# One more probability buffer, one fewer buffer for the moving operand, and its load five tiles later, in a four-layer attention kernel

## Chip, core and metric

The kernel runs on one core of one Trainium2 chip. The metric is the device time of one execution in microseconds (us). The engines are TensorE (PE; its weight loads are shown as PEld), VectorE (DVE), ScalarE (ACT), GpSimd (POOL) and SyncE (SP), whose queue issues every DMA of this kernel.

## What is computed

Four attention layers run one after the other on an image batch x of shape (2, 48, 48, 192), each as x = x + conv(gn(x)), where gn is a group norm over 32 groups. One layer, shortened:

```python
qkv = (x.reshape(B, S, dim) @ qkv_w + qkv_b).reshape(B, S, 3, nh, hd)   # S = 2304, nh = 12, hd = 16
attn = jnp.einsum('bqc,bkc->bqk', q * scale, k)
rel_h = jnp.einsum('bhwc,hkc->bhwk', r_q, Rh)
rel_w = jnp.einsum('bhwc,wkc->bhwk', r_q, Rw)
attn = attn + rel_h[:, :, :, :, None] + rel_w[:, :, :, None, :]
attn = jax.nn.softmax(attn, axis=-1)
out = (attn @ v) ... @ proj_w + proj_b
```

## The kernel before

**Units and tiles.** A stage is one layer of one image (8 stages); a unit `u` is one head of a stage (12 to a stage, 96 in all). A unit has 18 tiles `t` of 128 keys against all 2304 queries. Tile `t` belongs to row group `c = t // 3` and column third `t % 3`. For each tile PE computes five score matmuls (L751, `work<-moving,keys`, four of 512 columns and one of 256), ACT takes the exponential of each (L536, `probs<-work`), and PE multiplies the finished tile with the values (`attend`, L830, 16 small matmuls). Between the scores PE also runs five `max` matmuls a tile (L760), whose results DVE reduces (L640); they are the running maxima of the queries, 14 tiles ahead for the next unit. `rel` items (L776, tiles 0 to 11) compute the position terms two units ahead.

**Order on PE.** It is written out: within tile `t` the steps `i` = 0 to 4 each run their planned items and then one score; step 5 runs `attend(tile - 1)`. Work of the next or the last stage is added to certain units at tiles 12 to 17: `fin` (the projection) at the second and third unit of a stage, `gn` at the fourth, `qk` at the fifth to seventh, `v` at the eighth and ninth. In 39 of the 95 passages from one unit to the next the ending unit carries none of these; they are called plain below.

**Buffers.** `probs` is a ring of RING = 2 tiles of 128 x 2304 floats. ACT writes tile T at `T % RING` once PE has attended tile T - RING:

```python
if i == 0 and tile >= RING:
    act.wait_ge(attended, tile - RING + 1)
```

`moving` holds the right-hand operand of the scores in SLOTS = 5 slots; the third `th` of unit `u` takes slot `(3 * u + th) % SLOTS`. A slot's 113 partitions are 64 of the queries (twice 32 rows, 576 KB), 32 of the column terms (288 KB), 16 of the row terms of group `c` (144 KB, replaced five times a unit by `row_load`) and one of the negated maxima (9 KB, `top_load`). `slot_load` issues the first three, 1008 KB, in three DMAs. A score's first matmul of a tile waits in PE's order for its slot (`slot_in`).

**SP's order.** SP goes through the tiles too. At tile `t` it waits until PE has finished the tile's scores, then issues `row_load` for tile `t + 3`, and then what is due: t = 3 `slot_load` of the next unit's third 0; 7 and 8 the keys; t = 10 `slot_load` of third 1; t = 12 the image of unit u + 3 (576 KB); t = 13 and 14 the store of the position terms of unit u + 2, high and low parts (864 KB each); t = 15 both `top_load` of thirds 0 and 1; t = 16 `slot_load` and `top_load` of third 2. At the first tile of a stage `x_load` brings in 1728 KB ahead of that tile's rows (and at each second stage the weights); one more comes at unit 92. In the `qk` units `qk_store(g)` follows at t = 14 to 17 and at t = 0 and 1 of the next (two DMAs of 192 KB each).

**The qk loop.** ACT writes a projected block (L558), POOL splits it in two (L490, L492), SP stores it. Two blocks fit: POOL's split of block k waits for the store of block k - 2, ACT's block k for the split of k - 2. ACT's queue is in order, so the exponentials stand behind a waiting block, and PE's scores behind them.

**At the start** the one-hot constants come through `probs[:, 0]` and `probs[:, 1]`, the position tables through `full`.

Of the kernel before, what the change touches and what calls it, by code (L numbers as in the profile page):

```python
# [12 lines left out]
LAYERS, IMAGES, SIDE, CH, HEADS = 4, 2, 48, 192, 12  # L13
# [7 lines left out]
UNITS = STAGES * HEADS  # L21
# [8 lines left out]
QT = N // P  # L30
MAXB = 5
QCOL = N // 8
RING = 2
BANKS = 3
K_ROWS = 113
TBW = 2 * SIDE
# [3 lines left out]
SB = len(SPLIT)  # L40
MSPLIT = SPLIT[-1:] + SPLIT[:-1]
MT_AT = 2
SLOTS = 5
VCOL = DH + 1
SEED = 1597463007.0

# [65 lines left out]
def build(nc, a):  # L112
# [3 lines left out]
    with ExitStack() as ctx:  # L116
        def sb(name, shape, dt=F32):
            return ctx.enter_context(nc.sbuf_tensor(name, shape, dt))

        def sem(name):  # L120
            return ctx.enter_context(nc.semaphore(name))
# [8 lines left out]

        probs = sb("probs", [P, RING, N])
        moving = sb("moving", [P, SLOTS, N], F32R)
        keys = sb("keys", [P, 2, N], F32R)
        hi = sb("hi", [P, 2, N], F32R)
        mkeys = sb("mkeys", [P, 2, N], F32R)
        full = sb("full", [P, N])
# [32 lines left out]


        c_keys, c_max = probs[:, 0, :], probs[:, 1, :]
        c_tab = full[:, 0:LAYERS * 2 * TBW].rearrange("p (l d k) -> p l d k", l=LAYERS, d=2)
        c_tabl = full[:, 1024:1024 + LAYERS * 2 * TBW].rearrange("p (l d k) -> p l d k", l=LAYERS, d=2)

        work = ctx.enter_context(nc.psum_tensor("work", [P, 8, 512], F32))
        sums, score, aux = work[:, 0:2, :], work[:, 2:2 + BANKS, :], work[:, 5:5 + BANKS, :]
# [14 lines left out]
        keys_in = [sem("keys_in_0"), sem("keys_in_1")]  # L191
        slot_in = [sem(f"slot_in_{k}") for k in range(SLOTS)]
        rel_hi_stored = sem("rel_hi_stored")
# [23 lines left out]
        def slot_of(u, third):  # L217

            use, slot = divmod(THIRDS * u + third, SLOTS)
            return slot, use  # L220
# [5 lines left out]
        def scored(tile):  # L226

            return place["score", tile, SB - 1] + 1
# [10 lines left out]
        def _(sp):  # L239
# [5 lines left out]
            def x_load(s):  # L245
                sp.dma_start(xb[:, :, :], x_of(s)).then_inc(x_in, 16)

            def x_store(s):

                sp.wait_ge(dve_read, place["fin", s, NB - 1, 1] + 1)  # L250
                dst = (x_dram if s + IMAGES < STAGES else a["out"])[:, (s % IMAGES) * N:(s % IMAGES + 1) * N]
                sp.dma_start(dst.rearrange("(t p) n -> p t n", t=2), xb[:, :, :]).then_inc(x_stored, 16)

            def weights(l):
                for dst, name in ((wqk[:, :, :], "wqk"), (wv[:, :, :], "wv"), (bqk[:, :], "bqk"), (bv[:, :], "bv")):
                    sp.dma_start(dst, a[name][l]).then_inc(w_in, 16)

            def proj_weights(l):
                for dst, name in ((wproj[:, :, :], "wproj"), (bproj[:, :], "bproj")):
                    sp.dma_start(dst, a[name][l]).then_inc(wp_in, 16)  # L260
# [23 lines left out]
            def fullq_load(u):  # L284
                if u:
                    sp.wait_ge(rel_lo_stored, 32 * u)
                for p in (48, 112):
                    sp.dma_start(full[p:p + DH, :], q_rows(u)[0::2]).then_inc(fullq_in, 16)
# [15 lines left out]
            def row_load(u, c, third):  # L304
                slot, _ = slot_of(u, third)
                sp.dma_start(moving[96:112, slot, :].bitcast(F32), rel_dram[u % 3, 16 * c:16 * c + 16, :])\
                  .then_inc(slot_in[slot], 16)

            def slot_load(u, third):

                slot, _ = slot_of(u, third)
                sp.dma_start(moving[0:64, slot, :].bitcast(F32), q_rows(u).unsqueeze(1).broadcast_to((32, 2, N)))\
                  .then_inc(slot_in[slot], 16)
                sp.dma_start(moving[64:96, slot, :].bitcast(F32),
                             rel_dram[u % 3, 2 * SIDE + 32 * third:2 * SIDE + 32 * third + 32, :])\
                  .then_inc(slot_in[slot], 16)
                row_load(u, 0, third)
# [12 lines left out]
            def den_load(u):  # L330
                sp.wait_ge(o_read, 2 * (u + 1))
                sp.dma_start(den[:, :], oraw[DH::32, :, :].rearrange("j s n -> j (s n)")).then_inc(den_in, 16)
# [59 lines left out]
            for u in range(-2, UNITS):  # L392
                s, j = divmod(u, HEADS) if u >= 0 else (-1, -1)
                if j == 0:
                    sp.wait_ge(for_dve, place["v", s, QT // 2 - 1] + 1)
                    x_load(s - 1 if s else 1)
                    if s % 2 and s + 1 < STAGES:
                        sp.wait_ge(dve_read, place["v", s, QT // 2 - 1] + 1)
                        weights((s + 1) // 2)
                if j == 5 and s % 2 == 0 and s:  # L400
                    sp.wait_ge(for_dve, place["fin", s - 1, NB - 1, 1] + 1)
                    sp.wait_ge(dve_read, place["fin", s - 1, NB - 1, 1] + 1)
                    proj_weights(s // 2)
                if j == 3 and s:
                    x_store(s - 1)
                if u == UNITS - 4:
                    sp.wait_ge(x_stored, 16 * (STAGES - 1))
                    x_load(STAGES - 1)
                for t in range(TILES):
                    if u >= 0:  # L410
                        sp.wait_ge(for_act, scored(TILES * u + t))
                    if u >= 0 and t + 3 < TILES:
                        row_load(u, (t + 3) // 3, t % 3)
                    if t == 1 and u >= 1:
                        den_load(u - 1)
                    if t == 2 and u >= -1 and u + 2 < UNITS:
                        fullq_load(u + 2)
                    if t == 3 and 0 <= u + 1 < UNITS:

                        sp.wait_ge(rel_hi_stored, 32 * (u + 2))  # L420
                        sp.wait_ge(rel_lo_stored, 32 * (u + 2))
                        slot_load(u + 1, 0)
                    if t == 7 and u >= 1 and u + 1 < UNITS:
                        keys_load(u + 1)
                    if t == 8 and u >= 0 and u + 2 < UNITS:
                        mkeys_load(u + 2)
                    if t == 5 and u >= 1:
                        rec_store(u - 1)
                    if t == 6 and u >= 1:
                        rden_load(u - 1)  # L430
                    if t == 9 and u >= 1:
                        ao_store(u - 1)
                    if t in (10, 14) and s >= 1 and j in (1, 2):
                        for g in (0, 1) if t == 10 else (2,):
                            ao_load(s - 1, 3 * (j - 1) + g)
                    if t == 12 and u + 3 < UNITS:
                        image_load(u + 3)
                    if t == 13 and u + 2 < UNITS:
                        sp.wait_ge(hi_ready, NB * (u + 3))
                        rel_store(u + 2, hi[:, (u + 2) % 2, :].bitcast(F32), 0, rel_hi_stored)  # L440
                    if t == 14 and u + 2 < UNITS:
                        sp.wait_ge(lo_ready, NB * (u + 3))
                        rel_store(u + 2, full[:, :], 1, rel_lo_stored)
                    if t == 10 and 0 <= u + 1 < UNITS:
                        slot_load(u + 1, 1)
                    if t == 15 and 0 <= u + 1 < UNITS:
                        top_load(u + 1, 0)
                        top_load(u + 1, 1)
                    if t == 16 and 0 <= u + 1 < UNITS:
                        slot_load(u + 1, 2)  # L450
                        top_load(u + 1, 2)
                    if s + 1 < STAGES and 4 <= j < 7 and t >= 14:
                        qk_store(s + 1, j - 4, t - 14)
                    if s + 1 < STAGES and 5 <= j < 8 and t < 2:
                        qk_store(s + 1, j - 5, t + 4)
# [56 lines left out]
        def _(act):  # L512
# [14 lines left out]
            def consume(item):  # L527
# [3 lines left out]
                if item[0] == "score":  # L531
                    _, tile, i = item
                    lo, up = SPLIT[i]
                    if i == 0 and tile >= RING:
                        act.wait_ge(attended, tile - RING + 1)
                    act.activation(probs[:, tile % RING, lo:up], bank[:, 0:up - lo], ACT.Exp).then_inc(act_read, 1)  # L536
                elif item[0] == "rel":
# [183 lines left out]
        def _(pe):  # L721
# [96 lines left out]
            def attend(tile):  # L818
# [8 lines left out]
                for part in range(2):  # L827
                    for j in range(4):
                        at = (2 * j + part) * QCOL
                        mm = pe.matmul(sums[32 * j:32 * j + VCOL, part, 0:QCOL], vall[:, b * QT + t, h, :],  # L830
                                       probs[:, tile % RING, at:at + QCOL], start=(t == 0), stop=(t == TILES - 1))
                mm.then_inc(attended, 1)
# [73 lines left out]
```

## Time and profile before

| | us |
|---|---|
| median of 3 runs | 7086.87 (7080.95 to 7095.24) |
| the profiled execution's own time | 7095.24 |
| its span, first to last instruction | 7093.5 |
| PE matmuls busy in it | 6890.3 (97%) |
| VectorE busy | 5483.7 (77%) |
| ScalarE busy | 4636.6 (65%) |
| DMA, share of 16 engines' span in the main queue | 63.7% |

The profile comes from one execution. Its time is the highest of the three, 8.4 us above the median. Busy PE time holds matmuls that wait in the array as well as working ones; what counts as a stall is the idle time in front of an instruction, with the event that ended it.

### The profile page before, as it was taken

Reading aid. Unit: us, or ns where it says so; the run is one execution under the profiler, and the core shown is the slowest. Engines: PE = TensorE matmul, PEld = TensorE weight load, DVE = VectorE, ACT = ScalarE, POOL = GpSimd, SP = SyncE. Lnnn points to the kernel's source line nnn. Section 1 sums busy time; section 2 is a strip of 40 time slices with the busy share of each in tenths; the row PEclk is TensorE's granted clock in tenths of the full one; section 3 lists DMA queues with packets and bytes.
Section 4 is the critical chain, followed back from the end, with each engine's and each line's share of the span. In section 5 each row is a group of like instructions: output and inputs, shape, how many; then the busy total and the mean of one; then the engine's idle time right before and its main releaser. Section 6 shows DMA issues by size and latency. Waiting matters only on the chain.

```text
span 7093.5 us, 139267 instructions
## 1 busy us (share of the span) xinstructions
PE 6890.3 (97%) x53600; PEld 4290.1 (60%) x53600; DVE 5483.7 (77%) x10165; ACT 4636.6 (65%) x10033; POOL 932.8 (13%) x967
## 2 busy tenths in 40 slices
PE   7999999999999999999999999999999999999998
PEld 4655666556665566656666566665666556666664
DVE  6887878778887787877888778787788877888883
ACT  2766666666666666666776667666667666666775
POOL 2112110120101101011101111011111011010110
PEclk8999999999999999999999999999999999999999
DMA  5666676666766657666676666666566665676673
GB/s 149 140 138 145 137 149 150 140 145 137 151 147 138 150 131 154 145 141 147 135 153 147 142 142 143 145 153 140 136 145 145 150 146 137 141 157 143 145 148 92
DMA packets 306018, 1013.72 MB, mean 143 GB/s; under 512 B 107152, under 2 KB 196688, under 8 KB 215632
## 3 DMA queue, kind: packets, MB, share of 16 engines
q1 hardware_dynamic: 305360, 1004.81, 63.7%
q8 instruction: 429, 7.03, 0.5%
q14 instruction: 229, 1.88, 0.1%
HBM read 745.26 MB, written 255.69 MB: 141 GB/s over the span
## 4 chain that ended last, share of the span: by engine, by line
PE 90%; DMA 4%; DVE 3%; SPq 1%; POOL 1%; issue 1%; ACT 1%; POOLq 0%; ACTq 0%; DVEq 0%
PE work L760 30%; PE work L751 26%; PE work L830 25%; PE work L776 4%; DMA moving<-rel_scratch 2%; DMA qk_scratch<-back 2%; PE work L814 2%; PE work L795 2%; DVE mpart L640 1%; PE work L803 1%; SPq L372 1%; PE work L782 0%; POOL back L492 0%; ACT back L558 0%; SPq L328 0%
## 5 line engine op out<-in xcount | busy, mean ns | idle before, releaser
L640 DVE TENSOR_REDUCE mpart<-work 128x1 f32<-128x512 f32 (+1 forms) x8640 | 5081.0, 632 | 1305.4 <-PE work L760 1288.0
L536 ACT ACTIVATE probs<-work 128x512 f32<-128x512 f32 (+1 forms) x8640 | 4034.5, 557 | 790.3 <-PE work L751 774.5
L751 PE MATMUL work<-moving,keys 113*128 113x512 f32 (+1 forms) x8640 | 3410.3, 396 | 94.6 <-ACT back L558 60.9
L760 PE MATMUL work<-mkeys,hi 128*128 128x512 f32 (+1 forms) x8640 | 3455.3, 401 | 31.5 <-DVEq L655 19.4
L760 PEld LDWEIGHTS work<-mkeys,hi 128*128 128x128 f32 x8640 | 1649.4, 191 | 1175.2 <-DVE mpart L640 841.4
L830 PE MATMUL work<-probs,vall 128*17 128x288 f32 x27648 | 2038.4, 413 | 0.0
L751 PEld LDWEIGHTS work<-moving,keys 113*128 113x128 f32 x8640 | 1645.1, 191 | 628.4 <-ACT probs L536 201.2
L830 PEld LDWEIGHTS work<-probs,vall 128*17 128x17 f32 x27648 | 640.6, 97 | 796.1 <-ACT probs L536 236.3
L477 POOL TENSOR_TENSOR full<-full,hi 128x384 f32<-128x384 f32 x576 | 580.5, 1008 | 1653.0 <-DVE hi L683 1653.0
L519 ACT ACTIVATE full<-work 48x384 f32<-48x384 f32 x576 | 279.3, 486 | 620.2 <-PE work L776 620.2
L524 ACT ACTIVATE full<-work 48x384 f32<-48x384 f32 x576 | 278.8, 484 | 586.2 <-PE work L776 586.2
L482 POOL TENSOR_TENSOR rden<-oraw,rden 128x576 f32<-128x576 f32 x96 | 136.4, 1420 | 3990.1 <-DMA rden<-inverse_scratch 3990.1
L776 PE MATMUL work<-image,tab 128*48 128x48 f32 (+1 forms) x6912 | 497.8, 215 | 5.7 <-DMA image<-qk_scratch 5.7
L776 PEld LDWEIGHTS work<-image,tab 128*48 128x48 f32 x6912 | 488.6, 125 | 6.2 <-issue 6.0
L558 ACT ACTIVATE back<-work,bqks,qkscale 128x384 f32<-128x384 f32 x144 | 96.8, 672 | 365.9 <-PE work L795 239.4
L795 PE MATMUL work<-xb,wqk 96*128 96x384 f32 x576 | 217.0, 502 | 11.9 <-DVE xb L631 6.8
L683 DVE CAST hi<-full 128x384 fp32r<-128x384 f32 x576 | 206.1, 358 | 10.0 <-ACT full L524 10.0
L814 PE MATMUL work<-back,wproj 96*96 96x384 f32 x384 | 140.5, 492 | 17.7 <-issue 16.2
L492 POOL TENSOR_TENSOR back<-back,split_hi 128x384 f32<-128x384 f32 x144 | 144.3, 1002 | 11.5
L795 PEld LDWEIGHTS work<-xb,wqk 96*128 96x128 f32 x576 | 104.6, 200 | 61.8 <-ACT back L558 11.4
L647 DVE SCALAR_TENSOR_TENSOR xb<-work,bproj,xb 96x384 f32<-96x384 f32 x96 | 58.9, 613 | 98.6 <-PE work L814 98.6
L490 POOL CAST split_hi<-back 128x384 fp32r<-128x384 f32 x144 | 72.6, 504 | 470.6 <-DMA qk_scratch<-back 358.0
(42 smaller groups left out, 633.2 us busy)
## 6 DMA issues: line engine op xcount, KB each, us to landing
moving<-rel_scratch SPq DMA_DIRECT2D x1728, 144.0 KB
moving<-qk_scratch SPq DMA_DIRECT2D x288, 576.0 KB
rel_scratch<-hi SPq DMA_DIRECT2D x192, 432.0 KB, 5.6
rel_scratch<-full SPq DMA_DIRECT2D x192, 432.0 KB, 5.6
moving<-rel_scratch SPq DMA_DIRECT2D x288, 288.0 KB
image<-qk_scratch SPq DMA_DIRECT2D x384, 144.0 KB, 4.0
keys<-qk_scratch SPq DMA_DIRECT2D x192, 288.0 KB, 4.9
qk_scratch<-split_hi SPq DMA_DIRECT2D x144, 192.0 KB, 2.4
```

The lines of the kernel that those rows point to most:

```text
L477: pool.tensor_tensor(full[:, cols], full[:, cols], hi[:, u % 2, cols].bitcast(F32), ALU.subtract)\
L519: act.activation(to, bank[0:SIDE, 0:BLK].rearrange("p (x n) -> p x n", x=NB), ACT.Copy)\
L524: act.activation(to, bank[0:SIDE, 0:BLK].rearrange("p (w h) -> p h w", w=8), ACT.Copy)\
L536: act.activation(probs[:, tile % RING, lo:up], bank[:, 0:up - lo], ACT.Exp).then_inc(act_read, 1)
L640: dve.tensor_reduce(mpart[:, u % 2, q, m:m + 1], bank[:, 0:MSPLIT[m][1] - MSPLIT[m][0]], AX.X, ALU.max)\
L683: dve.tensor_copy(hi[:, u % 2, cols], full[:, cols]).then_inc(hi_ready, 1)
L751: pe.matmul(bank[:, 0:up - lo], tile_of(keys[0:K_ROWS, u % 2, :], c, third), moving[0:K_ROWS, slot_of(u, third)[0], lo:up], start=True, st ...
L760: pe.matmul(bank[:, 0:up - lo], hi[:, u % 2, q * P:(q + 1) * P], mkeys[:, u % 2, lo:up], start=True, stop=True).then_inc(for_dve, 1)
L776: mm = pe.matmul(to, tab[:, layer, d, SIDE - 1 - at:2 * SIDE - 1 - at], query, start=True, stop=True)
L795: mm = pe.matmul(bank[:, 0:BLK], wqk[:, t, m * P:(m + 1) * P], xb[:, t, g * BLK:(g + 1) * BLK], start=(t == 0), stop=(t == 1))
L814: mm = pe.matmul(bank[0:HALF, 0:BLK], wproj[:, t, m * HALF:(m + 1) * HALF], aob[:, k % 2, t, :], start=(t == 0), stop=(t == 1))
L830: mm = pe.matmul(sums[32 * j:32 * j + VCOL, part, 0:QCOL], vall[:, b * QT + t, h, :], probs[:, tile % RING, at:at + QCOL], start=(t == 0), ...
```

## The change

RING goes from 2 to 3 and SLOTS from 5 to 4. The start's tables come through the new third probability buffer and no longer through `full`. `slot_load(u + 1, 1)` moves in SP's order from tile 10 to tile 15, where it stands ahead of the two `top_load`. With four slots third 1 of the next unit takes the slot of third 0 of this one, which is read until the scores of tile 15. The sum of the two buffers' sizes stays the same.

```diff
-RING = 2
+RING = 3
...
-SLOTS = 5
+SLOTS = 4
...
-        c_tab = full[:, 0:LAYERS * 2 * TBW].rearrange("p (l d k) -> p l d k", l=LAYERS, d=2)
-        c_tabl = full[:, 1024:1024 + LAYERS * 2 * TBW].rearrange("p (l d k) -> p l d k", l=LAYERS, d=2)
+        c_tab = probs[:, 2, 0:LAYERS * 2 * TBW].rearrange("p (l d k) -> p l d k", l=LAYERS, d=2)
+        c_tabl = probs[:, 2, 1024:1024 + LAYERS * 2 * TBW].rearrange("p (l d k) -> p l d k", l=LAYERS, d=2)
...
-                    if t == 10 and 0 <= u + 1 < UNITS:
+                    if t == 15 and 0 <= u + 1 < UNITS:
                         slot_load(u + 1, 1)
-                    if t == 15 and 0 <= u + 1 < UNITS:
                         top_load(u + 1, 0)
                         top_load(u + 1, 1)
```

## Rows read from the trace of the kernel before

**Rows 1.** Page: busy time by engine, and the chain that ended last.
```profile
PE 6890.3 (97%) x53600; PEld 4290.1 (60%) x53600; DVE 5483.7 (77%) x10165; ACT 4636.6 (65%) x10033; POOL 932.8 (13%) x967
...
PE 90%; DMA 4%; DVE 3%; SPq 1%; POOL 1%; issue 1%; ACT 1%; POOLq 0%; ACTq 0%; DVEq 0%
```

**Rows 2.** Waits of the whole span: total us, times, longest us.
```profile
ACT probs L536 <- PE work L751: 774.5, 616, 6.7
...
PEld work L830 <- ACT probs L536: 236.3, 945, 0.4
...
PE work L751 <- ACT back L558: 60.9, 21, 4.4
...
PE work L751 <- DMA moving<-rel_scratch: 28.7, 12, 6.3
```

**Rows 3.** Page, costliest groups: the attend matmuls (last column: idle before).
```profile
L830 PE MATMUL work<-probs,vall 128*17 128x288 f32 x27648 | 2038.4, 413 | 0.0
```

**Rows 4.** Timeline of SP, tiles 14 to 16 of unit 58: start, us, what.
```profile
4428.12 2.31 SPq L328 DMA_DIRECT2D rel_scratch<-full  x2
4431.18 2.42 SPq L323 DMA_DIRECT2D moving<-mrow  x2
4434.58 0.59 SPq L312 DMA_DIRECT2D moving<-qk_scratch  x1
...
4436.30 0.75 SPq L323 DMA_DIRECT2D moving<-mrow  x1
```

**Rows 5.** Windows, same unit: last columns PE clock, DMA share, GB/s.
```profile
4433.00:4434.00 1.00, 1.00 (x6) 0.81 (x5) 0.96 (x3) 1.00 (x3) 0.00 (x0) 1.00 0.70 181
4434.00:4436.00 2.00, 2.00 (x21) 0.98 (x20) 1.54 (x4) 1.17 (x3) 0.00 (x0) 1.00 0.22 66
4436.00:4440.00 4.00, 4.00 (x33) 2.64 (x32) 3.33 (x6) 2.76 (x7) 0.00 (x0) 1.00 1.07 245
4440.00:4442.00 2.00, 2.00 (x16) 1.31 (x18) 1.89 (x4) 2.00 (x6) 0.00 (x0) 1.00 0.07 4
```

**Rows 6.** Windows of 1 us before three other plain passages, where the DMA falls quiet.
```profile
4367.00:4368.00 1.00, 1.00 (x6) 0.79 (x5) 0.96 (x3) 1.00 (x3) 0.00 (x0) 1.00 0.47 123
...
5245.00:5246.00 1.00, 1.00 (x17) 0.35 (x16) 1.00 (x2) 0.67 (x2) 0.00 (x0) 1.00 0.32 104
...
6728.00:6729.00 1.00, 1.00 (x12) 0.70 (x5) 0.55 (x2) 0.12 (x1) 0.00 (x0) 1.00 0.41 113
```

**Rows 7.** First scores of the next unit at these four passages (first, last start).
```profile
L751 PE MATMUL work<-moving,keys x2: 394/429/464, 4439.4 to 4439.9; 113*128 113x512 f32 x2
...
L751 PE MATMUL work<-moving,keys x2: 394/429/464, 4373.4 to 4373.9; 113*128 113x512 f32 x2
...
L751 PE MATMUL work<-moving,keys x1: 460/460/460, 5249.9 to 5249.9; 113*128 113x512 f32 x1
...
L751 PE MATMUL work<-moving,keys x1: 464/464/464, 6732.0 to 6732.0; 113*128 113x512 f32 x1
```

**Rows 8.** Window with the highest rate seen in a slot load.
```profile
4370.00:4371.00 1.00, 1.00 (x6) 0.81 (x5) 0.96 (x2) 0.80 (x2) 0.00 (x0) 1.00 1.15 341
```

**Rows 9.** Start of the fourth stage: SP's x load, and PE four tiles on.
```profile
2758.87 0.32 SPq L246 DMA_DIRECT2D xb<-x_scratch  x1
...
2777.95 0.80 PE L751 MATMUL work<-moving,keys 113*128 113x512 f32 x1 [6.35 <-DMA moving<-rel_scratch]
```

**Rows 10.** Windows after that stall, and at a shorter one of stage 8.
```profile
2778.00:2780.00 2.00, 2.00 (x5) 1.63 (x6) 0.69 (x1) 0.96 (x2) 0.00 (x0) 0.50 0.14 28
2780.00:2782.00 2.00, 2.00 (x10) 1.28 (x12) 1.61 (x3) 1.44 (x4) 0.00 (x0) 0.50 0.00 0
2782.00:2784.00 2.00, 2.00 (x23) 1.10 (x21) 0.89 (x2) 0.68 (x2) 0.00 (x0) 0.96 0.48 115
6264.00:6266.00 2.00, 0.73 (x3) 0.65 (x4) 0.14 (x1) 0.58 (x2) 0.00 (x0) 1.00 1.11 103
...
6265.27 0.50 PE L751 MATMUL work<-moving,keys 113*128 113x512 f32 x1 [1.41 <-DMA moving<-rel_scratch]
```

**Rows 11.** A qk unit: POOL's split of block 3, then ACT's block 5.
```profile
3125.40 0.50 POOL L490 CAST split_hi<-back 128x384 fp32r<-128x384 f32 x1 [0.39 <-DMA qk_scratch<-back]
3125.99 1.02 POOL L492 TENSOR_TENSOR back<-back,split_hi 128x384 f32<-128x384 f32 x1
...
3131.50 0.67 ACT L558 ACTIVATE back<-work,bqks,qkscale 128x384 f32<-128x384 f32 x1 [3.50 <-PE work L795]
```

## The prediction, made before the changed kernel ran

> **What bounds the kernel now.** I read the page first. PE is busy for 97% of the span and makes up 90% of the chain that ended last [rows 1]. So the time is PE's stream of matmuls plus whatever holds it up, and an edit counts only if it shortens that stream or changes a hold-up. The list of waits says what holds it up: blocks of the qk loop, 60.9 us in 21 waits, and the row parts of `moving`, 28.7 us in 12 waits [rows 2]. The second kind is what the change touches. The waits of ACT and of the weight loads are larger in sum, but they are not idle time of the matmuls: the attend matmuls have 0.0 us of it over 27648 instructions [rows 3]. Then I went to the timeline of SP, because SP issues every DMA, and to windows of 1 to 4 us, because only these show when the DMA engines are full and when they are free. The mean share of 63.7% hides that.
>
> **RING 2 to 3: nothing.** ACT's wait before tile T asks that tile T - 2 is attended. PE issues attend(T - 2) at the end of tile T - 1, and the first score of T after it, in the same in-order stream. ACT must wait for that score in any case. So whenever the score is there, the ring wait is already met. The waits agree: ACT's exponentials wait for L751, 774.5 us, and the list has no wait of ACT for L830 [rows 2]. The third buffer relaxes a wait that never ends last. PE's own attend waits only for exponentials, which the ring does not move. Cost and gain 0. If the order argument were wrong, the bound is the 236.3 us that weight loads of attend stood idle for ACT [rows 2]; see the rivals.
>
> **Tables through the third buffer: nothing.** It is the same DMA and the same four DVE operations ahead of the first tile; ACT reaches buffer 2 only at the third tile.
>
> **SLOTS 5 to 4: no extra instruction.** All DMAs and their bytes stay. What changes is when 1008 KB are moved, and what stands behind them in SP's queue.
>
> **What leaves tile 10.** There the load had room: it comes in nearly every unit, and PE waited for `moving` only 12 times in all [rows 2], about once a stage, behind `x_load` as shown below. What gains is the row load behind it, for tile 14, which needs no gain. I put this at 0.
>
> **What arrives at tile 15.** Take unit 58. At tile 14 SP issues the low store, at 4428.12, and its two issues take 2.31 us, which is back-pressure. At tile 15, 4431.18, it issues the two top loads; at 4434.58 (tile 16) the slot load of third 2 [rows 4]. The DMA works off the store until about 4434.0 and then runs at 66 GB/s for 2 us, so it is nearly idle, until the next slot load starts to flow at 4436 [rows 5]. The next unit's first score is at 4439.4 [rows 7]. It needs both parts of the slot, the top row last. Now 1008 KB stand ahead of that top row.
>
> How long is that? The same load at tile 16 flowed in the window 4436 to 4440 at 245 GB/s: 1.032 MB by 245 is 4.2 us [rows 5]. Bounds: 3.0 us at 341 GB/s, the best microsecond I found [rows 8], and 5.4 us, from the issue at 4434.58 to the DMA falling quiet at 4440 [rows 4, 5], which counts its start-up too. The flow here begins behind a backlog, so start-up is covered, and I take 4.2. To this I add 1.0 us from the last data to PE's release. This is an estimate: POOL was released no more than 0.4 us after a store's last data [rows 11], a small top-row transfer follows the big one, so 0.4 and 1.5 are its ends.
>
> [...]
>
> The room between the DMA falling quiet and the first score: 5.4 us at unit 58 [rows 5, 7]; at the others, reading the moment inside the window from its rate, 5.8 us (4367.6 to 4373.4), 4.4 (5245.5 to 5249.9) and 3.7 (6728.3 to 6732.0) [rows 6, 7]. The load with its tail needs 5.2. Stalls are then 0, 0, 0.8 and 1.5: mean 0.58. Only plain passages are this short, since `fin`, `gn`, `qk` and `v` items lengthen tiles 12 to 17 of the others. There are 39, so 39 x 0.58 = **22 us** (0 at 3.0 us of flow; about 70 at 5.4 us).
>
> **Third 2, queued behind.** Its flow began at 4436 after 2 us of near idleness. Now it begins when third 1 is through, at 4434.0 + 4.2 = 4438.2, so it is 2.2 to 2.5 us later. It is needed two tiles after the next unit's first, more than 7 us after 4439.4, and was quiet by 4440: room of over 6 us. Cost 0. SP itself is later by three issues (1.6 us as at tile 16), which fits into the 3.4 us of tile 15 nearly whole, and the queue is full meanwhile.
>
> **`x_load`, queued behind that.** At each stage's first tile 1.7 MB and more go out straight after third 2 (2758.87), and the row load of tile 3 behind them is what PE waits for, here 6.35 us [rows 9]. This chain is DMA-bound from tile 15 on, so the 2.5 us pass through it whole. It happens at 8 passages (units 12, 24 to 84, and 92; the first unit has no busy PE before it). 8 x 2.5 = 20 us, less the 0.5 us a passage already counted at the first score: **16 us** (8 with a quick load, 28 with a slow one).
>
> **PE's clock.** After the 6.35 us stall the granted clock was 0.50, the 1.2 GHz level, for about 4 us of work and then 0.96; after a stall of 1.41 us it stayed at 1.00 [rows 10]. So the 0 to 1.5 us stalls of the plain passages cost no clock. But three x loads whose stall is now 1.2 to 1.4 us go to nearly 4 us, and some long ones get longer. Half a clock over 3.4 us costs 1.7: three times that and one or two more, **7 us** (0 to 20).
>
> **qk units.** There `qk_store(1)` stands behind the moved load too. POOL's split of block 3 waits for the store before it and ended at 3127.01, and ACT's block 5 started at 3131.50 for a reason of its own [rows 11]. That is 4.5 us of room against 4.2 for the load and up to 0.8 for later issuing. Block 4, whose wait is the existing 60.9 us, hangs on the store of tile 14, which is ahead of the moved load. 21 units x 0.2 = **4 us** (0 to 25).
>
> **Sum.** 22 + 16 + 7 + 4 = 49 us on the profiled execution's 7095.2 us (span 7093.5 and 1.7 around it), so 7144 for such a run. That run was 8.4 us above the median of the three; on the median 7086.9 it is **7136 us**, 0.7% slower.
>
> **Rivals.**
> - *The load is hidden* (0.15). If the 16 DMA engines overlap the moved load with the backlog and it costs 3.0 us, the plain passages need 4.0 and only the tightest stall by 0.3: some 2 us. x loads: 8 x 1.0 = 8. qk: 0. Total about 10, so 7097, within 0.2%. For it: windows of up to 341 GB/s [rows 8]. Against it: they last a microsecond, and the mean over a whole load is 245.
> - *The ring did bind, and it is faster* (0.06). The place is the attend after each tile, where 945 weight loads stood idle for ACT [rows 2]. If a third buffer let ACT run ahead and all 236.3 us came through, the sum would be 7136 - 236 = 6900. It decides the sign once more than 49 of the 236 us (0.05 us at each of the 945) reach the matmuls. For it is a rule of the Trainium skill, page Perfetto Trace Analysis, section Optimization Strategy: the same gap again and again on the saturated engine can mean too few buffers. Against it: 0.0 us of idle before these matmuls [rows 3], and the order of the stream.
> - *The burst costs much more* (0.15). If the load takes 5.4 us in effect, a plain passage stalls by 6.4 - 4.8 = 1.6 us on average (62 us), the tightest by 2.7, and in perhaps a quarter of them the clock falls as well (17 us); x loads give 28 with 15 for the clock, and qk 21 x 1.5 = 31. Total 153: 7240. For it: SP's issues at tiles 14 and 15 show back-pressure already [rows 4]. Against: no data is added, and the DMA had 2 us of near idleness to lose first.
>
> The forecast has 0.62; 0.02 are left for what I do not see. A measurement of this kernel can tell about 0.2%, 14 us, from no change. Slower by more than that: 0.62 + 0.15 and a little, 0.78. Within: 0.16. Faster: 0.06. The range leaves out the faster case and the upper half of the last rival and takes in the hidden one: 7090 to 7200. The forecast's own range is 7110 to 7175.
>
> **What would show it.** Steps right: the list of waits has L751 waiting for DMA into `moving` some 30 more times, in all 60 to 80 us against 28.7, most at the first tile of a unit, about half a microsecond each; the x load waits grow from about 3.6 to about 6 us; the waits for ACT's block in qk units stay near 60.9; ACT still has no wait for L830. A step is wrong if the first tiles don't wait (the load is cheaper), if they wait over 1.5 us on average, or if new waits of block 5 in the qk units exceed 10 us. The forecast as a whole is wrong if PE's matmul time itself shrinks, which nothing here would explain.

## The result and the profile after

The changed kernel takes 7275.8 us (median of 4 runs, 7269.5 to 7281.2) against 7089.5 us of the kernel before (median of 4 as well): ratio 1.0264, 95% interval 1.0246 to 1.0282. The forecast was 7136 us, 0.7% slower, with a range of its own of 7110 to 7175 and an outer one of 7090 to 7200. It named the mechanism that is found below, but the measured 2.6% lie outside both.

The page of the changed kernel, busy time and chain:

```profile
span 7285.0 us, 139171 instructions
...
PE 6943.9 (95%) x53600; PEld 4318.7 (59%) x53600; DVE 5490.2 (75%) x10165; ACT 4652.3 (64%) x10033; POOL 931.5 (13%) x967
...
PE 88%; DMA 4%; DVE 3%; issue 2%; SPq 2%; POOL 1%; ACT 1%; POOLq 0%; ACTq 0%; DVEq 0%
```

Against [rows 1] PE is busy for 53.6 us more with the same 53600 matmuls: more of them ran at half clock. The mean granted clock says the same: 0.985 of 7093.5 us is 106 us short of full clock, 0.978 of 7285.0 us is 160 short, which is 54 more. In the chain the entry "issue" grew from 1% to 2%, and that is the place to look. The waits of PE's score matmuls (L750 here, L751 in [rows 2]):

```profile
PE work L750 <- issue: 96.1, 47, 3.9
...
PE work L750 <- ACT back L557: 80.5, 35, 4.3
...
PE work L750 <- DMA moving<-rel_scratch: 52.2, 9, 8.7
```

"Issue" means that the profile shows no event that ended the wait. The 47 waits of the first line all stand before the first score of a unit. What is due there is the top row, whose landing the profile could not name; that it is meant is shown below, where it is moved. The other two kinds were 60.9 us in 21 waits and 28.7 in 12 [rows 2]. Of the 80.5 us, 59.3 are the 21 old waits behind block 4, and 21.2 are 14 new ones behind block 5.

The idle time before the score matmuls stands on the two pages behind the last bar, before and after:

```profile
L751 PE MATMUL work<-moving,keys 113*128 113x512 f32 (+1 forms) x8640 | 3410.3, 396 | 94.6 <-ACT back L558 60.9
L750 PE MATMUL work<-moving,keys 113*128 113x512 f32 (+1 forms) x8640 | 3433.3, 398 | 233.7 <-issue 96.1
```

It rose by 139.1 us. With 53.6 more busy time that makes 192.7; the span grew by 191.5. So the whole loss is accounted for, within 2 us: 96.1 at the first tiles, 23.5 more behind the x load, 19.6 more behind the qk blocks, 53.6 of clock.

SP at the same passage as in [rows 4], tiles 14 to 16 of unit 58:

```profile
4535.32 1.70 SPq L328 DMA_DIRECT2D rel_scratch<-full  x2
4538.37 0.98 SPq L312 DMA_DIRECT2D moving<-qk_scratch  x1
4539.40 1.84 SPq L314 DMA_DIRECT2D moving<-rel_scratch  x1
4541.28 0.45 SPq L306 DMA_DIRECT2D moving<-rel_scratch  x1
4541.78 1.61 SPq L323 DMA_DIRECT2D moving<-mrow  x2
4543.43 0.59 SPq L312 DMA_DIRECT2D moving<-qk_scratch  x1
```

and the DMA in windows (last columns PE clock, DMA share, GB/s), then PE's first score of unit 59:

```profile
4534.00:4538.00 4.00, 4.00 (x30) 2.63 (x29) 3.39 (x6) 2.75 (x6) 0.00 (x0) 1.00 0.91 251
4538.00:4542.00 4.00, 4.00 (x36) 2.35 (x39) 3.51 (x7) 2.94 (x8) 0.00 (x0) 1.00 0.89 217
4542.00:4546.00 4.00, 4.00 (x42) 2.28 (x34) 3.51 (x7) 2.70 (x7) 0.00 (x0) 1.00 1.05 205
4546.00:4550.00 4.00, 2.23 (x16) 1.70 (x13) 1.31 (x4) 1.47 (x4) 0.00 (x0) 1.00 0.98 201
4550.00:4552.00 2.00, 2.00 (x22) 0.99 (x21) 1.73 (x3) 1.35 (x4) 0.00 (x0) 1.00 0.83 131
```

```profile
4548.51 0.47 PE L750 MATMUL work<-moving,keys 113*128 113x512 f32 x1 [1.77 <-issue]
```

In [rows 5] the DMA was nearly idle for 2 us between two loads. Here it is busy without a break from tile 14 until 4550: at 251 GB/s while the stores are worked off, and at 201 to 217 GB/s, not 245, once the moved load has been issued. It is so in all 39 plain passages: over the 8 us from the moved load's issue the median is 209 GB/s, where the load of tile 16 in the kernel before flowed at 247 (the same 4 us as in [rows 5]). SP issues the moved load at 4538.37, at once after tile 15's scores, and the top rows 3.4 us later. The first score starts 10.1 us after 4538.37. Before, the top rows went out at once after tile 15's scores (4431.18) and the first score started 8.2 us later.

Stalls of this length reach the clock, though not every time. The passage to unit 10, a stall of 2.35 us and the windows from it on (clock in the third column from the right):

```profile
908.68 0.47 PE L750 MATMUL work<-moving,keys 113*128 113x512 f32 x1 [2.35 <-issue]
```

```profile
908.00:910.00 2.00, 1.32 (x4) 1.12 (x5) 0.56 (x1) 0.74 (x2) 0.00 (x0) 0.81 1.05 221
910.00:912.00 2.00, 2.00 (x6) 1.32 (x4) 1.52 (x4) 1.49 (x3) 0.00 (x0) 0.50 0.64 112
912.00:914.00 2.00, 2.00 (x23) 0.99 (x23) 0.82 (x2) 0.55 (x2) 0.00 (x0) 0.84 0.30 79
```

In the windows of the passage to unit 59, with 1.77 us, it stayed at 1.00. The length of the stall alone does not decide: of the 47 first-tile stalls 19 were followed by half clock, the shortest of these after 1.87 us, while one of 2.81 us and one of 3.14 us were not.

### The profile page after: what moved, and what is told of

It is laid out like the page before. It is cut to its first block, busy times and chain, and to the rows that moved or that the text cites. A ratio compares the mean times of both kernels' runs of the same rounds, so it can differ in the third digit from the quotient of the medians.

```text
span 7285.0 us, 139171 instructions
## 1 busy us (share of the span) xinstructions
PE 6943.9 (95%) x53600; PEld 4318.7 (59%) x53600; DVE 5490.2 (75%) x10165; ACT 4652.3 (64%) x10033; POOL 931.5 (13%) x967
## 4 chain that ended last, share of the span: by engine, by line
PE 88%; DMA 4%; DVE 3%; issue 2%; SPq 2%; POOL 1%; ACT 1%; POOLq 0%; ACTq 0%; DVEq 0%
PE work L759 29%; PE work L750 25%; PE work L829 25%; PE work L775 4%; DMA qk_scratch<-back 2%; DMA moving<-rel_scratch 2%; PE work L813 2%; PE work L794 1%; DVE mpart L639 1%; PE work L802 1%; SPq L372 1%; PE work L781 0%; POOL back L491 0%; ACT back L557 0%; DVE xb L630 0%
## 5 line engine op out<-in xcount | busy, mean ns | idle before, releaser
L750 PE MATMUL work<-moving,keys 113*128 113x512 f32 (+1 forms) x8640 | 3433.3, 398 | 233.7 <-issue 96.1
L750 PEld LDWEIGHTS work<-moving,keys 113*128 113x128 f32 x8640 | 1657.9, 192 | 778.4 <-ACT probs L535 199.1
L829 PE MATMUL work<-probs,vall 128*17 128x288 f32 x27648 | 2047.7, 415 | 0.0
L829 PEld LDWEIGHTS work<-probs,vall 128*17 128x17 f32 x27648 | 642.0, 97 | 801.7 <-ACT probs L535 226.9
```

The source lines that it names most:

```text
L750: pe.matmul(bank[:, 0:up - lo], tile_of(keys[0:K_ROWS, u % 2, :], c, third), moving[0:K_ROWS, slot_of(u, third)[0], lo:up], start=True, st ...
```

## The experiments

Every ratio is against executions of the kernel before made beside that run (medians 7086.6 to 7091.6 us).

**The move alone.** Is it the move, the slots or the ring? The kernel before with the load moved, nothing else:

```diff
-                    if t == 10 and 0 <= u + 1 < UNITS:
+                    if t == 15 and 0 <= u + 1 < UNITS:
                         slot_load(u + 1, 1)
-                    if t == 15 and 0 <= u + 1 < UNITS:
                         top_load(u + 1, 0)
...
```

> The kernel before with one edit: the load of third 1 moved from tile 10 to tile 15, ahead of the two top rows; RING 2 and SLOTS 5 as before. Theory (the move alone costs the time, by putting 1008 KB ahead of the top rows): 7276 plus or minus 12, with PE idle 90 to 100 us at the first tile of the units. Rival (fewer slots or the third probability buffer have a cost of their own): clearly below 7276, nearer to 7136, my forecast.

Measured: 7283.6 us, ratio 1.0274 (1.0259 to 1.0289). The move alone makes the whole loss; the two ratios agree within their intervals. Its profile repeats that of the changed kernel:

```profile
PE work L750 <- issue: 95.6, 47, 3.5
```

**The ring.** The changed kernel with `RING = 2` (tables through `full` again):

> The changed kernel with RING back at 2 (SLOTS 4, the load at tile 15). Theory (the ring's wait never ends last): 7276 plus or minus 12, no wait of ScalarE for the attend matmuls. Rival (the third buffer gains something that the loss hides): slower than the changed kernel by over 0.3%, 7298 or more.

Measured: 7276.7 us, ratio 1.0265 (1.0250 to 1.0280), against 1.0264 with three buffers. The third buffer is worth nothing that could be measured here, and the place of the tables neither. ScalarE's waits in this run are for the scores, and none is for attend (L829), though here the ring has two buffers only:

```profile
ACT probs L535 <- PE work L750: 900.2, 712, 6.8
```

**The order at tile 15.** The changed kernel, with

```diff
                     if t == 15 and 0 <= u + 1 < UNITS:
-                        slot_load(u + 1, 1)
                         top_load(u + 1, 0)
                         top_load(u + 1, 1)
+                        slot_load(u + 1, 1)
```

> The changed kernel with the two top rows issued ahead of the moved load at tile 15. Theory (the first score waits for the top row queued behind 1008 KB): the 96 us at the first tile vanish. The whole burst still ends when it did, so third 2 now comes late for the third tile: about 1 us in 39 plain passages. Sum 7276 - 186 + 40 + 23 (x load) + 20 (block 5): 7150 to 7185. Rival (the burst as such, not the order, holds PE up): the wait moves whole to the second or third tile and the time stays above 7250.

Measured: 7275.2 us, ratio 1.0257 (1.0242 to 1.0273). The expectation of 7150 to 7185 missed; the rival holds. The waits before first tiles are gone, which shows that they were for the top row. But the time is the same. The score matmuls wait for:

```profile
PE work L750 <- ACT back L557: 95.1, 38, 4.2
PE work L750 <- DMA moving<-rel_scratch: 68.8, 10, 10.2
PE work L750 <- DMA moving<-mrow: 60.5, 37, 3.4
```

The waits for `mrow`, the source of the top rows, stand now at the third tile, for third 2, the last load of the burst. They take back 60.5 of the 96.1 us; most of the rest is 16.6 us more behind the x load and 14.6 more behind the blocks. One of the waits for `mrow`, at the third tile of unit 59:

```profile
4547.18 0.50 PE L750 MATMUL work<-moving,keys 113*128 113x512 f32 x1 [1.31 <-DMA moving<-mrow]
```

The order within the burst decides only which tile waits. The burst as a whole is too long for its stretch.

**Nothing behind the moved load.** The changed kernel, with third 2's load at tile 17:

```diff
-                    if t == 16 and 0 <= u + 1 < UNITS:
+                    if t == 17 and 0 <= u + 1 < UNITS:
                         slot_load(u + 1, 2)
```

> The changed kernel with the load and top row of third 2 at tile 17 instead of 16, so that nothing is issued behind the moved load for another tile. Theory (the DMA takes loads strictly in order, and the flow is 205 GB/s under a backlog where I took 245): the first-tile waits stay at 90 us or more, since what is behind cannot delay what is ahead. Rival (third 2's load takes a share of the flow while the top row is still under way): the first-tile waits fall to 60 us or less. In both cases third 2 itself may come late, 3.4 us later than now, so the time may rise to 7300.

Measured: 7276.4 us, ratio 1.0263 (1.0246 to 1.0281).

```profile
PE work L750 <- issue: 89.5, 45, 3.3
...
PE work L750 <- DMA moving<-mrow: 10.9, 11, 1.8
```

The first-tile waits hardly move (89.5 for 96.1, where the theory had 90 or more and the rival 60 or less), so what is issued behind takes next to nothing from the top row. The delay comes from what is ahead of it.

**How much must be moved?** Two doses on the kernel before: 432 of the 1008 KB at tile 15, and 720 KB.

```diff
-                    if t == 10 and 0 <= u + 1 < UNITS:
-                        slot_load(u + 1, 1)
+                    if t == 10 and 0 <= u + 1 < UNITS:
+                        slot_load(u + 1, 1, 0)
                     if t == 15 and 0 <= u + 1 < UNITS:
+                        slot_load(u + 1, 1, 1)
                         top_load(u + 1, 0)
...
```

(part 0 is the 576 KB, part 1 the 288 and 144 KB; for 720 KB the 288 KB stay behind alone)

> The kernel before with only the second and third DMA of the load of third 1 (288 and 144 KB) moved to tile 15 ahead of the top rows; the 576 KB of queries stay at tile 10. Theory (the delay goes with the bytes ahead of the top row; 1008 KB cost some 6.3 us, so 432 KB some 2.7): delay and tail stay inside the 4.8 us of room in most passages, first-tile waits under 10 us, 7090 to 7120. Rival (the cost is one of issuing and of the number of DMAs ahead): over half of the loss stays, 7190 or more.

> The kernel before with 720 of the 1008 KB of third 1 (576 and 144 KB, first and third DMA) moved to tile 15 ahead of the top rows, the 288 KB staying at tile 10. With 432 KB there was no first-tile wait, with 1008 KB 96 us in 47 passages. Theory (delay in proportion to the bytes ahead, about 5.9 us for 1008 KB, against 4 us of slack): 4.2 us, first-tile waits of 10 to 35 us, time 7112 to 7160. Rival (the 576 KB load, which reads each query row twice, is the slow part by itself): waits of 60 us or more and 7200 or more.

Measured: 7112.0 us, ratio 1.0034 (1.0021 to 1.0047), with 432 KB, and 7140.7 us, ratio 1.0074 (1.0059 to 1.0089), with 720 KB; both inside what was expected. With 432 KB there is no first-tile wait at all. Its span is 23.4 us longer: 14.0 of these are at the x load (42.7 us in 9 waits for 28.7 in 12), and 10.5 are PE's busy time (6900.8 us). With 720 KB:

```profile
PE work L755 <- issue: 10.2, 17, 1.6
```

So the first-tile waits are 0, 10 and 96 us for 432, 720 and 1008 KB. The room takes in 432 KB whole and nearly all of 720 KB (17 waits, 0.6 us on average); with 1008 KB all 47 passages stall, by 2.04 us on average. In the two smaller doses two DMAs stand ahead of the top rows, so the difference between them goes with the bytes and not with the number of DMAs. Most of the loss with 720 KB is not at the first tiles: 26.2 us more are behind the x load (54.9 us in 9 waits).

**Taking bytes out of the burst.** The changed kernel with all of its order at tile 15, but with the stores of the position terms cut into column halves, the first halves at tile 11:

```diff
+                    if t == 11 and u + 2 < UNITS:
+                        sp.wait_ge(hi_ready, NB * (u + 2) + NB // 2)
+                        rel_store(u + 2, hi[:, (u + 2) % 2, :].bitcast(F32), 0, rel_hi_stored, 0)
+                        sp.wait_ge(lo_ready, NB * (u + 2) + NB // 2)
+                        rel_store(u + 2, full[:, :], 1, rel_lo_stored, 0)
...
```

> The changed kernel with the stores of the position terms in two column halves each: the first halves (864 KB together) at tile 11, the second halves at tiles 13 and 14 as before, so tiles 13 and 14 carry half the bytes. All else, the order at tile 15 too, as in the changed kernel. Theory (too many bytes between tile 12 and the next unit's tile 2; 864 KB of them move into the room that tile 10 left): the first-tile waits fall from 96 us to under 15 and the time to 7276 - 96 - 25 - 20 = 7135, plus or minus 20. Rival (the top row is late because it stands right behind the moved load, whatever is ahead of it): first-tile waits above 60 us, 7230 or more.

Measured: 7134.1 us, ratio 1.0061 (1.0046 to 1.0076). First-tile waits are 2.7 us in place of 96.1. The waits of the score matmuls that are left:

```profile
PE work L756 <- ACT back L563: 62.1, 22, 3.8
PE work L756 <- DMA moving<-rel_scratch: 49.4, 9, 8.0
...
PE work L756 <- issue: 2.7, 6, 0.8
```

Together with the order experiment this shows the cause of the first-tile waits: too many bytes in the stretch between tile 12 and the next unit's third tile. The load still stands ahead of the top rows; with 864 KB less in that stretch they hardly wait for it. The 0.6% that is left is mostly 20.7 us more behind the x load and 16.0 us more of busy time (6906.3 us). The waits behind blocks have about the sum of the kernel before, but they stand at block 5 now and no longer at block 4.

**The x load.** The changed kernel with the x load at tile 4 of a stage's first unit and no longer ahead of tile 0:

> The changed kernel with the x load of each stage at tile 4 of the first unit instead of ahead of tile 0. Theory (8 waits of 6.5 us at tile 3 are the x load behind the burst): the 52 us go and some 3.4 us of half clock each time with half its cost, 7276 - 52 - 15 = 7209, plus or minus 10; the first-tile waits of 96 us stay. Rival (it only moves to other row loads): 7250 or more.

Measured: 7271.2 us, ratio 1.0248 (1.0230 to 1.0265). The expectation, 7209 plus or minus 10, missed and the rival holds: the waits at tile 3 vanish and 41.8 us of the same kind stand at tile 8, behind the 1728 KB at their new place.

**The kernel before without its own holds.** If the account is right, the kernel before can gain by it too. In the qk units the store of block 0 goes ahead of the low store, and the x load to tile 4:

```diff
+                    if s + 1 < STAGES and 4 <= j < 7 and t == 14:
+                        qk_store(s + 1, j - 4, 0)
                     if t == 14 and u + 2 < UNITS:
                         sp.wait_ge(lo_ready, NB * (u + 3))
...
```

> The kernel before with two of its own waits taken away: the x load at tile 4, and in the qk units the store of block 0 ahead of the 864 KB low store at tile 14. Theory (the holds of the kernel before are both transfers standing behind a large one in the same queue): the 27 us at tile 3 and the 60 us of block 4 go, with most of the half clock that follows them (33 stretches, some 50 us): 7087 - 27 - 60 - 50 = 6950, plus or minus 20. Rival (block 4 waits for GpSimd's own work, or another transfer ends last): 7020 or more.

Measured: 7015.3 us, ratio 0.9893 (0.9878 to 0.9907), a smaller gain than expected (6930 to 6970 us). The half on the blocks was right: all of the 60.9 us behind block 4 are gone, so it had waited for that store. The half on the x load missed, as it again only moved, and its waits grew from 28.7 to 42.1 us:

```profile
PE work L753 <- DMA moving<-rel_scratch: 42.1, 10, 6.8
```

So, on top of that, the x load was cut in three, and the weights went to tile 11:

```diff
+                    if t in (5, 6, 9) and (j == 0 or u == UNITS - 4):
+                        x_part(STAGES - 1 if j else s - 1 if s else 1, (5, 6, 9).index(t))
...
```

> The kernel before with the store of block 0 ahead of the low store (as in the run with the x load at tile 4), and the x load cut into three column parts of 576 KB at tiles 5, 6 and 9 of the first unit, the weights at tile 11. Theory (a hold comes only when over about 1 MB is issued at one place, with a small load needed three tiles later behind it): the waits of 42 us at tile 8 go, with half clock at most 40 us left: 7015 - 42 - 20 = 6953, plus or minus 15. Rival (the x load costs its time wherever it goes): 7000 or more.

Measured: 6958.1 us, ratio 0.9815 (0.9798 to 0.9831). It beats both kernels: 1.9% under the kernel before, 4.4% under the changed one. PE is busy for 98% of its span, the mean clock is 0.992, and of waits for `moving` there is left:

```profile
PE work L758 <- DMA moving<-rel_scratch: 7.1, 6, 2.2
```

## Why the prediction was wrong, step by step

- **Ring, slots, tables: nothing.** Right. The move alone gives 1.0274, the move with ring, slots and tables 1.0264, and ring 2 against 3 is 1.0265 against 1.0264.
- **What leaves tile 10: nothing.** No gain of it shows; with 432 KB moved the time only rises.
- **What arrives at tile 15.** This is the step that failed, in its size. The mechanism was right: the top row behind the load, waits before the first score. Its sum was 39 x 0.58 = 22 us; measured are 47 x 2.04 = 96.1. That is 74 us of what the forecast lacks; 47 more are the clock, 16 the qk units and 7.5 the x load, all below. The number of passages was too small: the passages from the ninth unit of a stage to the tenth belong to the short ones too (its `v` items fill only tiles 12 to 14), seven of them, and unit 0 waits as well. And the load with its tail was put at 5.2 us. A mean room of 4.8 and a mean stall of 2.04, with no plain passage spared, make it 6.8, beyond even the 6.4 of my third rival. I had read 245 GB/s from a load that flowed alone out of a nearly idle queue, and used it inside a backlog, where the windows show 201 to 217; why it flows slower there no run tells. At 205 the 1.032 MB take 5.0 us. The tail was put a little low too. Its 0.4 us of [rows 11] is POOL's idle time before its instruction, which is no measure of the way from the last data to the release. In the changed kernel all 47 first scores start 1.0 to 1.7 us (median 1.2) after the last 512-byte packet of the two top rows. With 5.0 and 1.2 some 0.6 us of the 6.8 stay open: that later loads take a share is excluded by the run with third 2 at tile 17, and nothing else was tried. The range had a slip as well: 5.4 us of flow give 39 x 1.6 = 62 us by the forecast's own rival, not 70.
- **Third 2, queued behind: cost 0, room of over 6 us.** The cost was 0 in the changed kernel, but only because the stall at the first tile gave third 2 the time; the room was read wrongly. With the top rows first it cost 60.5 us at the third tile. I gave the load a flow of 4.2 us behind third 1's 4.2, and never added up the burst as one stretch.
- **x load: 16 us.** Measured 23.5 more, in 9 waits. The eight passages of the forecast give 20.1 of it, near the 16, and unit 0, which was left out, the rest.
- **Clock: 7 us.** Measured 53.6. It followed from the first error: I had stalls of 0 to 1.5 us and took one of 1.41 us as proof that they cost no clock. They were 2.04 on average, up to 3.9, and half clock followed 19 of the 47. The 3.4 us at half clock that the sum multiplies with is in none of its rows; [rows 10] show about 4.
- **qk units: 4 us.** Measured 19.6 more: block 4 as before, as forecast, and 21.2 us in 14 new waits behind block 5, within the forecast's 0 to 25 but over the 10 us that it had named as the sign of a wrong step. If the room was 4.5 us, the delay was again larger than 4.2 plus 0.8; neither was measured by itself.
- **Rivals.** The hidden load is excluded by the result. The ring is excluded by the run with RING 2. The costly burst, at 0.15, came nearest, and its 7240 is still 36 us too low.

## What to carry to other kernels

When a transfer moves, sum the bytes of the whole stretch in which it now stands, up to the last thing that is due, and divide by a rate read inside a backlog; fitting each load alone into the gap before it misses a pile-up. Changing the order inside a full stretch only moves the wait (7275 against 7276 us here); moving bytes out of it removes it. And one stall seen to cost no clock does not make others of about its length free: here half clock followed 19 of 47 stalls between 0.5 and 3.9 us. State the sum with the clock's cost and without it.

## What the runs showed that I had not expected

The loss does not grow in proportion to the bytes: 432, 720 and 1008 KB at tile 15 gave ratios of 1.0034, 1.0074 and 1.0274. The last 288 KB cost five times what the 288 before them did. Of the gain of the best kernel (6958 us) a part is clock: PE's matmuls are busy for 6846.0 us in it, against 6890.3 before [rows 1], with the same 53600 instructions.
